# Attention heads in steps of two score tiles, with the keys' low part made by GpSimd

## The chip, the cores and the metric

The kernel runs on one core of one Trainium2 chip. The time is the device time of one execution in microseconds (us), and less is better. Engines are called as in the profile: PE is TensorE (PEld its weight loads), DVE is VectorE, ACT is ScalarE, POOL is GpSimd, and SP is SyncE, whose queue issues the DMAs (SPq).

## The reference, cut to what matters

Four graph layers follow each other on x of 8 batches, 1024 nodes and 64 channels, all in float32. The change touches the attention heads of the third layer alone (8 heads, 8 batches, HID = 128):

```python
def gat_layer(x, graph, W, b):
    h = x @ W
    s = jnp.einsum('bnd,bmd->bnm', h, h) * graph
    s = jnp.where(s == 0.0, NEG_INF, s)
    a = jax.nn.softmax(s, axis=2)
    return jnp.einsum('bnm,bmd->bnd', a, h) + b
heads = jax.vmap(lambda W, b: gat_layer(flow_x, graph, W, b))(Wh, bh)
x = jax.nn.leaky_relu(cat, negative_slope=0.01)      # cat: the heads side by side
out = gat_layer(x, graph, W_out, b_out)
```

## The kernel before, in words

Layers run one after the other. The heads are the function `heads`, from about 430 to 2200 us of the profiled execution. After them `output_attention` does the output layer of the same kind, and it shares the class `Attention`.

`heads` makes 64 passes, one for each batch and head. In a pass the 1024 x 1024 scores are made in 8 tiles of 128 rows by 1024 columns, j = 0 to 7. What the engines do for one tile:

- PE, `scores_by_rows` (L1102): float32 is split into a high and a low float32r part, so a tile is three products, (x high, v high), (x low, v high), (x high, v low), each in two halves of 512 columns that use 64 rows of the array. v = -(x M), the keys, is made once for a pass.
- DVE, `multiply` (L1136): the scores in PSUM times the graph's rows, into `score`, a ring of four tiles. `find_zeros` (L1142) marks zeros in a second tile, and `mask` (L1147) adds them and takes the row minimum. The order is multiply j, mask j-1, find_zeros j.
- ACT, `exponents` (L1160): exp of the tile in place, with its row sums.
- PE, `turn` (L1113): eight 128 x 128 transposes into the two PSUM tiles `turned`.
- ACT, `keep_turned` (L1166): two copies from there into `prob_t`.
- PE, `mix_values` (L1123): after every second tile, eight products of earlier probabilities with the values, into `o_ps`. Four such groups complete one half of 512 columns.

Each pass has further work that goes through one PSUM tile, `misc`, by turns: `make_v` (L1246), the next pass's v; `head_out` (L1253), twice, a half of the previous pass's output times the head's weights; `project` (L1260), that output times its part of W_out. The third of the four head pairs of a batch is "turning": each of its two passes also transposes half of the next but one batch's x (`turn_x`, L1237) and splits it (`split_x` on ACT, `low_x` on DVE at L1464). ACT reads `misc` in `v_part` (v high), `add_bias` (two activations for a half of the output) and `keep_part`. DVE's `low_v` (L1471) makes v low from `misc` and v high. POOL adds up the leaky ReLU (`leaky`) and the projection, and copies weights. The sums' reciprocals (`invert`) go through DRAM by two DMAs of SP (`spread`, L1268) and come back spread over all partitions, for `normalise` (L1477) on DVE.

Each engine runs its own instruction stream in order, written out by hand, with semaphores between them. On PE a step j is scores of tile j+3, turn of tile j, on odd j a group of `mix_values`, and then at j = 0 and 5 `head_out`, at j = 2 `make_v`, at j = 7 `project`. On ACT a step is exponents of tile j+1, then `keep_turned` of tile j. DVE is two to three tiles ahead of `turn`. The loops run over four pairs of batches on PE and over batches elsewhere; within a batch the first two head pairs are a loop and the last two are written out.

## Time and profile before

| | us |
|---|---|
| Time, median of 3 runs | 2622.8 (2617.69 to 2623.33) |
| Profiled execution, its own time | 2620.17 |
| Its span, first to last instruction | 2618.4 |
| Mean granted TensorE clock | 0.969 |

| Engine | Busy us | Share of the span |
|---|---|---|
| PE | 2434.1 | 93% |
| DVE | 2199.7 | 84% |
| ACT | 1866.0 | 71% |
| POOL | 623.6 | 24% |

Busy time is the time in which at least one instruction of the engine runs. Instructions overlap in their pipelines, so the sum of durations is larger, and the ends of matmuls are modelled. What a group of PE instructions takes is therefore read as the distance from its start to the start of the next group.

### The profile page before, as it was taken

The numbers are of one execution on the slowest core, as the hardware profiler recorded it, in microseconds if no ns is written. First come the engines' busy times: TensorE is split into PE (matmuls) and PEld (weight loads), VectorE is DVE, ScalarE is ACT, GpSimd is POOL, SyncE is SP. The second block draws the span as 40 slices with busy tenths as digits, with TensorE's granted clock in tenths as the row PEclk, the third lists the DMA queues.
The fourth block names the chain that finished last, engine by engine and source line by source line (L and its number), as shares of the span: only waits on it lengthen the run. The fifth ranks groups of instructions, "written<-read, shape, count | busy, mean of one in ns | idle before, by whom it ended". The sixth has DMA issues, their size and how long they took to land. (4 is left out here: it accounts for less than half of the span.)

```text
span 2618.4 us, 46424 instructions
## 1 busy us (share of the span) xinstructions
PE 2434.1 (93%) x14465; PEld 1481.0 (57%) x14465; DVE 2199.7 (84%) x3328; ACT 1866.0 (71%) x3477; POOL 623.6 (24%) x674
## 2 busy tenths in 40 slices
PE   4989976999999999999999999999999997999399
PEld 4779964555554554555555555555555553555277
DVE  5247747999999999999989999999999995999622
ACT  4436643888787888888778788878878885888453
POOL 1027822112221211212112121211212112444300
PEclk9989987999999999999999999999999998999699
DMA  4022100000111010100101111010010101000001
GB/s 116 0 41 51 40 13 25 21 17 21 22 20 21 18 25 17 22 21 21 21 18 20 21 22 21 17 22 21 21 21 18 24 18 45 1 0 0 0 1 32
DMA packets 94029, 58.65 MB, mean 22 GB/s; under 512 B 73608, under 2 KB 75152, under 8 KB 93712
## 3 DMA queue, kind: packets, MB, share of 16 engines
q1 hardware_dynamic: 93840, 56.33, 9.7%
q8 instruction: 94, 1.54, 0.3%
q14 instruction: 95, 0.78, 0.1%
HBM read 44.51 MB, written 4.46 MB: 19 GB/s over the span
## 5 line engine op out<-in xcount | busy, mean ns | idle before, releaser
L1162 ACT ACTIVATE scoreh<-scoreh,lowh 128x1024 f32<-128x1024 f32 x513 | 590.9, 1152 | 235.2 <-DVE lowh L1149 213.2
L1139 DVE TENSOR_TENSOR scoreh<-s_psh,adjs 128x1024 f32<-128x1024 f32 x514 | 623.9, 1214 | 44.6 <-PE s_psh L1109 30.4
L1149 DVE CUSTOM_DVE_ANT_0 scoreh<-scoreh,zeroh 128x1024 f32<-128x1024 f32 x513 | 653.3, 1273 | 0.0
L1119 PE MATMUL turnedh<-ident,scoreh 128*128 128x128 f32 x4096 | 563.6, 281 | 17.4 <-ACT prob_th L1172 12.3
L1172 ACT ACTIVATE prob_th<-turnedh 128x512 f32<-128x512 f32 x1024 | 550.7, 591 | 17.4 <-PE turnedh L1119 15.7
L1119 PEld LDWEIGHTS turnedh<-ident,scoreh 128*128 128x128 f32 x4096 | 439.6, 141 | 211.0 <-issue 135.8
L1129 PE MATMUL o_psh<-prob_th,valuesh 128*64 128x512 f32 x2064 | 499.5, 605 | 0.0
L1408 POOL TENSOR_TENSOR cat<-cat,positive 128x512 f32<-128x512 f32 x130 | 167.5, 1288 | 1005.0 <-ACT positive L1361 1005.0
L1144 DVE TENSOR_SCALAR zeroh<-scoreh 128x1024 f32<-128x1024 f32 x514 | 367.1, 714 | 0.1
L1109 PE MATMUL s_psh<-v_hh,xx_hh 64*128 64x512 f32 x1030 | 259.3, 499 | 11.5 <-issue 8.4
L1109 PEld LDWEIGHTS s_psh<-v_hh,xx_hh 64*128 64x128 f32 x1030 | 96.4, 184 | 301.7 <-issue 187.6
L1129 PEld LDWEIGHTS o_psh<-prob_th,valuesh 128*64 128x64 f32 x2064 | 125.4, 136 | 191.4 <-issue 190.5
L1109 PE MATMUL s_psh<-v_hh,xx_lh 64*128 64x512 f32 x1030 | 206.1, 395 | 0.0
L1109 PE MATMUL s_psh<-v_lh,xx_hh 64*128 64x512 f32 x1030 | 205.9, 393 | 0.0
L1257 PE MATMUL misch<-o_norm,w_now 128*128 128x512 f32 x260 | 142.1, 628 | 5.8 <-DVE o_norm L1481 5.8
L811 ACT ACTIVATE w_rows<-prod,emb_t 128x128 f32<-128x128 f32 x256 | 73.0, 368 | 74.4 <-issue 54.2
L1109 PEld LDWEIGHTS s_psh<-v_lh,xx_hh 64*128 64x128 f32 x1030 | 98.5, 186 | 22.6
L397 PE MATMUL turned<-ident,rows 128*128 128x128 f32 x320 | 49.1, 309 | 65.6 <-ACT rows L436 65.6
L1449 POOL CAST m_now<-m_pair 128x256 fp32r (+1 forms) x64 | 49.5, 774 | 242.7 <-PE misch L1251 242.7
L471 DVE TENSOR_TENSOR cols_l<-turned,cols_h 128x512 fp32r<-128x512 f32 x80 | 51.9, 686 | 62.1 <-ACT cols_h L444 62.1
L1109 PEld LDWEIGHTS s_psh<-v_hh,xx_lh 64*128 64x128 f32 x1030 | 98.3, 188 | 0.1
L1359 ACT ACTIVATE cat<-misch,w_now 128x512 f32<-128x512 f32 x130 | 89.7, 690 | 12.1 <-PE misch L1257 6.9
(228 smaller groups left out, 3902.6 us busy)
## 6 DMA issues: line engine op xcount, KB each, us to landing
rinv_rows<-rinv_line SPq DMA_DIRECT2D x129, 256.0 KB, 4.1
node_a<-y SPq DMA_DIRECT2D x21, 256.0 KB, 3.5
adjs<-in_adj SPq DMA_DIRECT2D x8, 512.0 KB, 6.7
rinv_line<-rinvh SPq DMA_DIRECT2D x129, 2.0 KB, 1.4
res<-in_x SPq DMA_DIRECT2D x8, 256.0 KB, 4.9
res_kept<-res SPq DMA_DIRECT2D x8, 256.0 KB, 2.0
res_again<-res_kept SPq DMA_DIRECT2D x1, 2048.0 KB, 7.8
out<-res_again SPq DMA_DIRECT2D x8, 256.0 KB, 2.6
```

The source lines that it names most:

```text
L811: ins = nc.scalar.activation(scaled[:, pair % 2, half, d - DV], late[half][:, :, d - DV], ACT.Copy, scale=emb_t[:, t % 2, dd:dd + 1])
L1109: ins = nc.tensor.matmul(self.s_ps[j % 2][:, half * HN:(half + 1) * HN], x[rows, xx, js], v[rows, slot], start=(n == 0), stop=(n == 2))
L1119: ins = nc.tensor.transpose(self.turned[k][:, m * P:(m + 1) * P], self.score[:, j % 4, c:c + P], ident[:])
L1129: ins = nc.tensor.matmul(self.o_ps[(m % 2) * C:(m % 2 + 1) * C, :], self.values[:, slot, m, :], self.prob_t[:, half, m, :], start=(m < 2), ...
L1139: nc.vector.tensor_tensor(self.score[:, j % 4, :], self.s_ps[j % 2][:], adjs[:, j, :], ALU.mult)\
L1144: nc.vector.tensor_scalar(self.zero[:, j % 2, :], self.score[:, j % 4, :], 0.0, -NEG_INF, ALU.is_equal, ALU.mult).then_inc(self.zero_ok, 1)
L1149: nc.vector.tensor_tensor_reduce(self.score[:, j % 4, :], self.score[:, j % 4, :], self.zero[:, j % 2, :], 1.0, 3.0e38, ALU.add, ALU.min, ...
L1162: nc.scalar.activation(self.score[:, j % 4, :], self.score[:, j % 4, :], ACT.Exp, scale=-1.0, bias=self.low[:, slot, j:j + 1], accum_out=s ...
L1172: nc.scalar.activation(self.prob_t[:, j // 4, 4 * k:4 * k + 4, (j % 4) * P:(j % 4 + 1) * P], self.turned[k][:].rearrange("p (m n) -> p m n ...
L1257: nc.tensor.matmul(misc[:], w_now[:, slot, 0:HID], o_norm[:, half], start=True, stop=True)\
L1359: nc.scalar.activation(cat[:, halves(half)], misc[:], ACT.Identity, bias=w_now[:, slot, HID:HID + 1], scale=SLOPE)
L1408: nc.gpsimd.tensor_tensor(cat[:, halves(half)], cat[:, halves(half)], positive[:], ALU.add)\
```

## The change

PE, ACT and DVE go over the tiles in four steps q of two, j = 2q and j + 1. On PE a step is: turn j, scores of j+4 and of j+5 one behind the other, one use of `misc` (q = 0 `make_v`, q = 1 and 2 `head_out`, q = 3 `project`), turn j+1, and a group of `mix_values`. In turning passes the use at q = 1 is `turn_x`, the two `head_out` come before and behind the second half of step 2, and `project` ends step 3. ACT does `keep_turned` j, exponents j+2, its read of `misc`, `keep_turned` j+1, exponents j+3. DVE is four tiles ahead of `turn` instead of two to three, and waits on odd tiles for the turn of the tile whose place in the ring it writes. `normalise` comes ahead of tiles 4 and 8, `invert` behind tiles 7 and 11, so that `spread` handles both halves of the same pass.

`low_v` leaves DVE. ACT copies `misc` a second time into `v_full`, not rounded to float32r, behind a wait for the previous use of `v_full`; POOL subtracts v high from it. PE waits for POOL's result before it makes the next pass's first scores.

```diff
+    v_full = sb("v_full", [P, HN], ctx=ctx)
...
-    CAT, V, PROJ = (0, 2), 1, 3
+    V, CAT, PROJ = 0, (1, 2), 3
...
             for s in range(2):
                 p = 2 * i + s
-                spread(sp, 1 - s, 1, 2 * p + 1, 2 * p + 1, p + 1)
-                spread(sp, s, 0, 2 * p + 2, 2 * p + 1, p + 1)
-        p = PASSES
-        spread(sp, 1, 1, 2 * p + 1, 2 * p + 1, p + 1)
-        sp.wait_ge(rows_ok[0], 16 * p + 1)
-        sp.wait_ge(rows_ok[1], 16 * p + 16)
+                for half in range(2):
+                    spread(sp, s, half, 2 * p + half + 1, 2 * p + half + 1, p + 1)
+        for half in range(2):
+            sp.wait_ge(rows_ok[half], 16 * PASSES + 1)
...
         make_v(pe, 2, 0, 1)
-        pe.wait_ge(misc_used, 4)
-        for j in range(3):
+        pe.wait_ge(v_ok, 1)
+        for j in range(4):
             att.scores_by_rows(pe, 0, 0, j, j)
         pe.wait_ge(att.start_ok, 5)
...
-                for j in range(T):
-                    g = T * p + j
-                    if j < 5:
-                        att.scores_by_rows(pe, s, c, j + 3, g + 3)
-                    else:
-                        if j == 5:
-                            pe.wait_ge(misc_used, at + V + 2)
-                        att.scores_by_rows(pe, 1 - s, xx_next, j - 5, g + 3)
-                    att.turn(pe, j, g)
-                    for quarter in (j % 4 - 1, j % 4) if j % 2 else ():
-                        if j < 4:
+                for q in range(4):
+                    j = 2 * q
+                    att.turn(pe, j, T * p + j)
+                    for t in (j + 4, j + 5):
+                        if q < 2:
+                            att.scores_by_rows(pe, s, c, t, T * p + t)
+                        else:
+                            if t == T:
+                                pe.wait_ge(v_ok, p + 2)
+                            att.scores_by_rows(pe, 1 - s, xx_next, t - T, T * p + t)
+                    if q == 0:
+                        make_v(pe, at + V, xx_next, p + 2)
+                    elif turning and q == 1:
+                        turn_x(pe, at + V + 1, s, b + 2)
+                    elif turning and q == 2:
+                        head_out(pe, 1 - s, p, at + late(CAT[0], turning), 0)
+                    elif not turning and q == 3:
+                        project(pe, p, at + PROJ, w_now[:, 1 - s, HID + 2:])
+                    elif not turning:
+                        head_out(pe, 1 - s, p, at + CAT[q - 1], q - 1)
+                    att.turn(pe, j + 1, T * p + j + 1)
+                    for quarter in (j % 4, j % 4 + 1):
+                        if q < 2:
                             att.mix_values(pe, 1 - s, 1, quarter, 2 * p, T * p - 1)
                         else:
                             if quarter == 0:
                                 pe.wait_ge(values_ok, p + 1)
                             att.mix_values(pe, s, 0, quarter, 2 * p + 1, T * p + 3)
-                    if j in (0, 5):
-                        head_out(pe, 1 - s, p, at + late(CAT[j // 5], turning), j // 5)
-                    elif j == 2:
-                        make_v(pe, at + V, xx_next, p + 2)
-                    elif j == 3 and turning:
-                        turn_x(pe, at + V + 1, s, b + 2)
-                    if j == 7:
+                    if turning and q == 2:
+                        head_out(pe, 1 - s, p, at + late(CAT[1], turning), 1)
+                    elif turning and q == 3:
                         project(pe, p, at + late(PROJ, turning), w_now[:, 1 - s, HID + 2:])
...
-    def v_part(a, use, slot):
+    def v_part(a, use, slot, taken=None):
         a.wait_ge(misc_ok, use + 1)
-        nc.scalar.activation(att.v_h[:, slot], misc[:], ACT.Copy, scale=-1.0).then_inc(v_high, 1)
+        nc.scalar.activation(att.v_h[:, slot], misc[:], ACT.Copy, scale=-1.0)
+        if taken is not None:
+            wait_apart(a, v_ok, taken)
+        nc.scalar.activation(v_full[:], misc[:], ACT.Copy, scale=-1.0).then_inc(misc_used, 1)
...
-        att.exponents(a, 0, 0, 0)
+        for j in range(2):
+            att.exponents(a, 0, j, j)
...
-                    for j in range(T):
+                    for q in range(4):
+                        j = 2 * q
                         g = T * p + j
-                        if j == 3:
-                            v_part(a, at + V, 1 - s)
-                        if j == 4 and turning:
+                        att.keep_turned(a, j, g, 2 * p + j // 4)
+                        att.exponents(a, s if q < 3 else 1 - s, (j + 2) % T, g + 2)
+                        if q == 0:
+                            v_part(a, at + V, 1 - s, p + 1)
+                        elif turning and q == 1:
                             wait_apart(a, misc_ok, at + V + 2)
                             split_x(a, (b + 1) % 2, s)
-                        if j in (1, 7):
-                            add_bias(a, 1 - s, p, at + late(CAT[j // 7], turning), j // 7)
-                        if j == 2:
+                        elif turning and q == 2:
+                            add_bias(a, 1 - s, p, at + late(CAT[0], turning), 0)
+                        elif not turning and q == 3:
+                            keep_part(a, p, at + PROJ)
+                        elif not turning:
+                            add_bias(a, 1 - s, p, at + CAT[q - 1], q - 1)
+                        att.keep_turned(a, j + 1, g + 1, 2 * p + j // 4)
+                        att.exponents(a, s if q < 3 else 1 - s, (j + 3) % T, g + 3)
+                        if q == 1:
                             nc.scalar.activation(att.values[:, s], act[:, :, b, :], ACT.Copy)\
                                 .then_inc(values_ok, 1)
-                        att.exponents(a, s if j < T - 1 else 1 - s, (j + 1) % T, g + 1)
-                        att.keep_turned(a, j, g, 2 * p + j // 4)
-                    keep_part(a, p, at + late(PROJ, turning))
+                        if turning and q == 2:
+                            add_bias(a, 1 - s, p, at + late(CAT[1], turning), 1)
+                        elif turning and q == 3:
+                            keep_part(a, p, at + late(PROJ, turning))
...
+    def low_v(pool, use, slot):
+
+        wait_apart(pool, misc_used, use + 2)
+        nc.gpsimd.tensor_tensor(att.v_l[:, slot], v_full[:], att.v_h[:, slot].bitcast(F32), ALU.subtract)\
+            .then_inc(v_ok, 1)
...
+        low_v(pool, 2, 0)
...
+                    wait_apart(pool, misc_used, at + 1)
+                    nc.gpsimd.tensor_copy(w_now[:, s], w_heads[:, (2 * i + s) % H, :]).then_inc(w_ok, 1)
+                    slot = (H * b + 2 * i + s + H - 2) // H
+                    nc.gpsimd.tensor_tensor(proj[:, slot, :], proj[:, slot, :], part[:], ALU.add)\
+                        .then_inc(proj_ok, 1)
+                    low_v(pool, at + V, 1 - s)
+                    nc.gpsimd.tensor_copy(m_now[:], m_pair[:, (2 * i + s + 2) % H]).then_inc(m_ok, 1)
+                    leaky(pool, at + late(CAT[0], turning), 0)
+                    if turning and s:
+                        wait_apart(pool, misc_ok, at + V + 2)
+                        stage_x((b + 2) % B)
+                    leaky(pool, at + late(CAT[1], turning), 1)
...
-    def low_v(v, count, slot):
-        v.wait_ge(v_high, count)
-        nc.vector.scalar_tensor_tensor(out=att.v_l[:, slot], in0=misc[:], scalar=-1.0,
-                                       in1=att.v_h[:, slot].bitcast(F32), op0=ALU.mult,
-                                       op1=ALU.subtract).then_inc(misc_used, 1)
...
         v.wait_ge(att.av_ok, 2 * p + half + 1)
-        v.wait_ge(rows_ok[half], 16 * p + (16 if half else 1))
+        v.wait_ge(rows_ok[half], 16 * p + 1)
...
-        low_v(v, 1, 0)
-        for j in range(2):
+        for j in range(4):
             att.multiply(v, j, j)
+            if j:
+                att.mask(v, 0, j - 1, j - 1)
             att.find_zeros(v, j, j)
-        att.mask(v, 0, 0, 0)
         with v.Fori(0, B) as b:
             for i, turning in pairs(v):
                 for s in range(2):
                     p = H * b + 2 * i + s
-                    for j in range(2, T + 2):
+                    for j in range(4, T + 4):
                         g = T * p + j
+                        if j in (4, 8):
+                            normalise(v, p, j // 8)
+                        if j % 2:
+                            v.wait_ge(att.turned_ok, 2 * (g - 4) + 2)
+                        att.multiply(v, j % T, g)
+                        att.mask(v, s if j <= T else 1 - s, (j - 1) % T, g - 1)
+                        att.find_zeros(v, j % T, g)
                         if j == 7 and turning:
                             v.wait_ge(xx_high, 2 * b + s + 3)
                             low_x(v, (b + 1) % 2, s)
-                        if j in (3, 7):
-                            normalise(v, p, j // 7)
-                        if j == 6:
-                            low_v(v, p + 2, 1 - s)
-                        att.multiply(v, j % T, g)
-                        att.mask(v, s if j <= T else 1 - s, (j - 1) % T, g - 1)
-                        att.find_zeros(v, j % T, g)
-                        if j == 2:
-                            att.invert(v, 1 - s, 1, T * p)
-                        if j == 5:
-                            att.invert(v, s, 0, T * p + 4)
+                        if j in (7, 11):
+                            att.invert(v, s, j // 8, T * p + 4 * (j // 8) + 4)
         p = PASSES
-        att.invert(v, 1, 1, T * p)
         for half in range(2):
             normalise(v, p, half)
```

## Rows read from the trace of the kernel before

**Rows 1.** Stretches: length, busy us of PE, PEld, DVE, ACT, POOL; PEclk, DMA, GB/s
```profile
946.78:973.07 26.29, 26.29 (x159) 14.00 (x157) 25.90 (x38) 21.66 (x40) 4.85 (x5) 1.00 0.12 20
999.36:1027.51 28.15, 27.34 (x162) 14.27 (x160) 26.98 (x40) 22.50 (x42) 4.93 (x5) 1.00 0.07 20
1027.51:1055.94 28.43, 27.37 (x162) 14.31 (x161) 27.17 (x40) 22.86 (x42) 6.31 (x7) 1.00 0.11 20
```

**Rows 2.** PE in order of time, last normal pass: start, us, line, out<-in, count
```profile
2160.93 0.50 PE L1109 MATMUL s_psh<-v_hh,xx_hh 64*128 64x512 f32 x2
2161.27 0.39 PE L1109 MATMUL s_psh<-v_hh,xx_lh 64*128 64x512 f32 x2
2161.50 0.40 PE L1109 MATMUL s_psh<-v_lh,xx_hh 64*128 64x512 f32 x2
2161.83 1.09 PE L1119 MATMUL turnedh<-ident,scoreh 128*128 128x128 f32 x8
2162.76 1.02 PE L1257 MATMUL misch<-o_norm,w_now 128*128 128x512 f32 x2
...
2164.61 1.09 PE L1119 MATMUL turnedh<-ident,scoreh 128*128 128x128 f32 x8
2165.63 1.94 PE L1129 MATMUL o_psh<-prob_th,valuesh 128*64 128x512 f32 x8
2167.50 0.50 PE L1109 MATMUL s_psh<-v_hh,xx_hh 64*128 64x512 f32 x2
...
2169.24 0.48 PE L1249 MATMUL misch<-keys_h,m_now 128*128 128x512 f32 x1
...
2170.12 0.52 PE L1109 MATMUL s_psh<-v_hh,xx_hh 64*128 64x512 f32 x2
...
2174.83 1.09 PE L1119 MATMUL turnedh<-ident,scoreh 128*128 128x128 f32 x8
2175.86 0.51 PE L1109 MATMUL s_psh<-v_hh,xx_hh 64*128 64x512 f32 x2
...
2179.65 1.12 PE L1257 MATMUL misch<-o_norm,w_now 128*128 128x512 f32 x2
2180.71 0.50 PE L1109 MATMUL s_psh<-v_hh,xx_hh 64*128 64x512 f32 x2
```

**Rows 3.** PE ahead of the loop, at half clock: two score tiles back to back
```profile
441.34 0.63 PE L1109 MATMUL s_psh<-v_hh,xx_lh 64*128 64x512 f32 x2
441.77 0.63 PE L1109 MATMUL s_psh<-v_lh,xx_hh 64*128 64x512 f32 x2
442.19 0.63 PE L1109 MATMUL s_psh<-v_hh,xx_hh 64*128 64x512 f32 x2
```

**Rows 4.** Groups by line, heads: count | busy, mean ns | idle before, releaser
```profile
L1149 DVE CUSTOM_DVE_ANT_0 scoreh<-scoreh,zeroh 128x1024 f32<-128x1024 f32 x513 | 653.3, 1273 | 0.0
L1473 DVE SCALAR_TENSOR_TENSOR v_lh<-misch,v_hh 128x512 fp32r<-128x512 f32 x65 | 42.5, 654 | 2.4 <-ACT v_hh L1352 2.4
L1352 ACT ACTIVATE v_hh<-misch 128x512 fp32r<-128x512 f32 x64 | 38.3, 599 | 2.9
```

**Rows 5.** Groups by line, output attention (its own low part of the keys)
```profile
L1559 POOL TENSOR_TENSOR v_lo<-g_now,v_ho 128x512 fp32r<-128x512 f32 x10 | 15.8, 1575 | 18.9 <-ACT v_ho L1684 18.9
```

**Rows 6.** In order of time: POOL beside a mask on DVE
```profile
1023.50 1.28 POOL L1408 TENSOR_TENSOR cat<-cat,positive 128x512 f32<-128x512 f32 x1 [1.87 <-ACT positive L1361]
...
1024.38 1.48 DVE L1149 CUSTOM_DVE_ANT_0 scoreh<-scoreh,zeroh 128x1024 f32<-128x1024 f32 x1
```

**Rows 7.** In order of time, second turning pass: [idle before, releaser]
```profile
1034.40 0.69 DVE L1466 TENSOR_TENSOR xx_lh<-misch,xx_hh 128x512 f32 x1 [0.93 <-ACT keys_h L1348]
...
1036.18 1.14 PE L1119 MATMUL turnedh<-ident,scoreh 128*128 128x128 f32 x8 [0.50 <-ACT prob_th L1172]
```

**Rows 8.** DMA issues on the page: count, KB each, us from issue to landing
```profile
rinv_rows<-rinv_line SPq DMA_DIRECT2D x129, 256.0 KB, 4.1
```

More of the change, by code:

```diff
@@ L1425, in _ @@
                     nc.gpsimd.memset(proj[:], 0.0).then_inc(zeroed, 1)
[L1426 to L1427 removed]
+                    for half in range(2):
+                        nc.gpsimd.memset(rinv_rows[:, half], 1.0).then_inc(rows_ok[half], 1)
                     nc.gpsimd.tensor_copy(w_now[:, 1], w_heads[:, H - 1, :]).then_inc(w_ok, 1)
[L1429 removed]
+                    pool.wait_ge(zeroed, 1)
                     with pool.Fori(0, B) as b:
```

26 lines of the change are left out of this document (2 added, 24 removed).

## The prediction

> **What bounds the kernel now.** I read the page's slices first. The heads fill two thirds of the span, and in them PE and DVE both stand at 9 tenths. So the busy times of single passes come next: three stretches, each from one pass's `make_v` to the next one's [rows 1]. In the first, a normal pass, PE is busy for all 26.29 us and DVE for 25.90; ACT has 21.66 and POOL 4.85. 48 of the 64 passes are of this kind. The other two are the turning passes, of 28.15 and 28.43 us, and there are 16. In them PE is idle for 0.8 to 1.1 us and DVE for 1.2. PE is the bound of a normal pass and DVE stands 0.4 us behind it, so a gain needs both. In a turning pass it is the order that costs: DVE's `low_x` waits 0.93 us for ACT's split, and the turn behind it waits for ACT in its turn [rows 7].
>
> Since PE never rests in a normal pass, only cheaper issue can shorten it. PE in order of time shows the price of each group, from its start to the next group's start [rows 2]: scores 0.90 (in steps of 0.34, 0.23 and 0.33), a turn 1.02 ahead of a mix and 1.03 ahead of scores, but 0.93 ahead of `head_out`; a mix 1.87; `make_v` 0.88; `head_out` behind a mix 1.06. The inner step of the scores is 0.23, so a score tile pays some 0.1 us on coming in and 0.1 on going out. The turn pays 0.09 less where the next group uses the whole array as it does (`head_out`).
>
> **PE under the change.** A step of two tiles has its two score tiles together. Whether the seam between them is free is shown once, ahead of the loop at half clock: the steps are 0.43 within a tile and 0.42 across the seam [rows 3]. So the pair costs 0.34 + 0.23 + 0.23 and then 0.23 + 0.23 + 0.33, 1.59 instead of 1.80. With `make_v` and `head_out` now ahead of a turn, each takes the 0.09 off that the turn shows: 0.79 and 0.97. `project` is half of a mix group with a change of shape on both sides: between 0.94 (half of 1.87) and 1.06; I take 1.0. The steps are then
> q = 0: 1.03 + 1.59 + 0.79 + 1.02 + 1.87 = 6.30;
> q = 1 and 2: 1.03 + 1.59 + 0.97 + 1.02 + 1.87 = 6.48 each;
> q = 3: 1.03 + 1.59 + 1.0 + 1.02 + 1.87 = 6.51.
> Together 25.77, or 0.52 less than 26.29. If a turn behind `make_v` or `head_out` comes in more cheaply too, it is 25.5; if the seam costs the full 0.2 four times it is 26.5.
>
> **DVE.** `low_v` leaves: 0.65 us [rows 4], of which some 0.05 overlapped its neighbours, so 25.90 - 0.6 = 25.3. The price is on POOL: the same subtraction in the output attention takes 1.58 us there, held up by DVE at times [rows 5], and a POOL add 1.28. POOL beside DVE isn't free. A mask ran 1.48 us with an add beside it, against a mean of 1.27 [rows 4, 6]; the add had 0.40 us left when the mask began, and the mask lost 0.2 to 0.3. The new subtraction can cost DVE nothing (beside a multiply), 0.3 (as in that row) or, all of it beside masks, 0.6 and more. I take 0.2: it starts when ACT's second copy is done, by the phases below at about 5 us of step 0, while DVE begins a multiply. DVE then needs 25.5 a pass, under PE's 25.8.
>
> **ACT.** The second copy costs 0.60 [rows 4], so 22.3 of 25.8 us; the idle 3.5 us hide it. Its wait is for POOL's subtraction of the pass before, 20 us old. Queued behind it are `keep_turned` and exponents, for which PE waits; without that cover they would lose POOL's 1.3 to 1.6.
>
> **Do the waits fit?** Times from the start of turn j, by the prices above: scores j+4 at 1.03, j+5 at 1.8, the `misc` use at 2.6, turn j+1 at 3.6, mix at 4.6, next step at 6.5. DVE can multiply tile j+4 when its last product is done, 0.57 + 0.40 behind its start [rows 2], at 2.0. A tile costs it about 3.0 with its share of POOL's disturbance, so it asks for tile j+5 at 5.0. The new wait there is for turn j+1, done at 3.6 + 1.09 = 4.7. It is hidden by 0.3 us; behind a late turn are the multiply, the mask and with them the exponents. DVE ends the step at 8.0, or 8.7 with `normalise`, and the next multiply is due at 8.5: late by 0.2 in two of four steps, made good in the others. PE feels it only if the multiply of tile j+3 isn't done when scores j+5 want its PSUM at 1.8. It is done at -0.3, which leaves 2.1 us. ACT reads `misc` from 3.6 to 4.8 and has both `keep_turned` done by 5.8, and turn j+2 wants the first tile at 6.5: a cover of 0.7, the thinnest. Exponents run two tiles ahead, which leaves the turn 3 us.
>
> The low keys are due at the first next scores, 14 us into the pass. POOL has them by 7 in spite of the weight copy and projection add queued ahead of it; behind it are the next weights and `leaky`, whose result `project` wants at 22. On SP the reciprocals of half 0 leave DVE at about 14.5; two DMAs, the longer of 4.1 us [rows 8], end by 21, and `normalise` wants them at 27. Half 1 follows half 0 in the queue with the same distance. These edits, the changed starts of the counters and `zeroed` cost nothing.
>
> **Turning passes.** PE: 25.8 plus four transposes, half a turn, 0.5 to 0.6: 26.4. DVE: 27.1 - 0.6 + 0.2 = 26.7, so DVE is the bound. Its wait for the split goes: `turn_x` is at 9.1 and ACT through by 11.1, and DVE comes to `low_x` at 14.3. Late next is PE: `low_x` frees `misc` at 15.6, and `head_out` wants it at 15.5. I take 0.4 us for such meetings: 27.1 instead of the mean of 28.29 (bounds 26.7 and 28.3).
>
> **Sum.** 48 x 0.5 = 24 and 16 x 1.2 = 19. Ahead of the loop DVE does two tiles more but the first turn waits for the exponents as before: nothing, within 2 us. At the end, the last reciprocals are inverted after tile 11, about 3 us later against the turn, of which the earlier mix hides most: 1 lost. The stalls at the batches' loop ends stay (a deeper ring may save up to 4). So 42 less: 2620.2 - 42 = 2578 in the profiled execution's own time (1.8 over its span, 2.6 under the median of the runs). Against that median it is 2581; I say 2579.
>
> **The rivals.**
> A, the forecast: 2565 to 2590. Chance 0.57.
> B, the seam isn't free at full clock, where a step has less room to load weights. For it: rows 3 are at half clock. Against it: the inner step also loads weights, and is 0.23. Normal passes then gain nothing and turning ones 19: 2601. Chance 0.13, of which 0.03 within 0.2%.
> C, POOL costs DVE 0.6 a pass: DVE 25.9, a normal pass 25.95 (16 gained) and a turning one 27.5 (13 gained): 2591. Chance 0.10.
> D, on the slower side: POOL's subtraction locks DVE out for its whole length, since `mask` reads both its inputs from SBUF and so do they share the way in. DVE has 25.3 + 1.58 = 26.9, which decides from the point where the loss passes 1.0 a pass (25.3 + 1.0 = 26.3); 48 x 0.6 = 29 lost. A turning pass has 26.5 + 1.58 + 0.4 = 28.5, 3 lost: 2652. Against it: the row shows 0.2 to 0.3 for 0.40 of overlap, and multiplies don't seem to suffer. Chance 0.06.
> E, the wait for turn j+1 ties DVE to PE, so that it never makes good its two `normalise` of 0.7: 27.1 in a normal pass, 38 lost, turning ones as now: 2659. It needs turn j+1 to be done later than 5.0. Chance 0.04.
> F, both engines at their lower ends, 25.5 and 26.7: 38 + 26 gained, 2556. Chance 0.10.
>
> Of D the Trainium skill (SBUF — State Buffer, "Who interferes with whom") says that a VectorE instruction with two SBUF inputs contends with a GpSimd one that reads SBUF, and that in VectorE's 2-port modes whoever issues first holds the shared ports for the whole instruction. With a hold of 1.58 us a pass the time would be D's; the trace agrees on the contention, not on its length, as the mask lost less than the overlap of 0.40.
>
> **How the numbers follow.** The time is A's. Faster by over 0.2% (5 us, about what a measurement of this kernel can tell from no change): 0.57 + 0.10 + 0.10 + 0.10 = 0.87. Within: 0.03. Slower: 0.06 + 0.04 = 0.10. The range of 2554 to 2610 takes in A, B but for its upper end, C and most of F, and leaves out about 0.16.
>
> **What would show it.** In the profile after: two score tiles 1.59 apart in all, first start to the next group's start (A) or 1.8 (B); normal passes of 25.8 and turning ones of 27.1 in the stretches; DVE busy 25.3 to 25.7 a pass (A), 25.9 (C) or all of 26.9 (D), and the mean of `mask` near 1.27 or well over it; multiplies that wait for PE's turn on odd tiles in E. PE idle in normal passes ahead of turns, with ACT's `keep_turned` as releaser, would prove my 0.7 us of cover wrong, and a score tile waiting for the low keys my order of POOL.

## The result, and the profile after

The changed kernel takes 2604.86 us (median of 5 runs, 2600.04 to 2607.8) against 2622.8 before (5 runs, 2617.69 to 2623.49): a ratio of 0.9932, 95% interval 0.9917 to 0.9948. It is faster by 18 us where 42 were forecast. The profiled executions went from 2620.17 to 2604.96 us, their spans from 2618.4 to 2603.2, 15.2 less; the sums below are made against these 15.2.

Three stretches of the kernel after, each from one `make_v` to the next, in the columns of [rows 1]: a normal pass, then the pair of turning passes.

```profile
940.64:966.22 25.58, 25.58 (x158) 14.51 (x156) 25.28 (x37) 21.91 (x41) 7.29 (x6) 1.00 0.08 21
991.80:1018.26 26.46, 25.95 (x162) 15.12 (x160) 26.43 (x36) 21.87 (x42) 6.95 (x5) 1.00 0.11 21
1018.26:1048.98 30.72, 27.88 (x162) 15.84 (x160) 29.31 (x44) 23.95 (x43) 12.35 (x10) 0.94 0.09 18
```

The normal pass is 0.7 us shorter than before, more than was forecast. The first turning pass too is better than the forecast mean of 27.1, though DVE is busy in all of it. The second is 2.3 longer than before: DVE is busy for 2.1 us more than in the same pass of before although `low_v` has left it, and the granted clock falls to 0.94.

The groups that answer to [rows 4] and [rows 5] (count | busy, mean ns | idle before), and the group that grew, `find_zeros` on L1144:

```profile
L1149 DVE CUSTOM_DVE_ANT_0 scoreh<-scoreh,zeroh 128x1024 f32<-128x1024 f32 x515 | 651.2, 1264 | 0.0
L1144 DVE TENSOR_SCALAR zeroh<-scoreh 128x1024 f32<-128x1024 f32 x516 | 414.1, 803 | 0.0
L1434 POOL TENSOR_TENSOR v_lh<-v_full,v_hh 128x512 fp32r<-128x512 f32 x65 | 105.0, 1616 | 268.8 <-ACT v_full L1361 268.8
L1258 PE MATMUL misch<-o_norm,w_now 128*128 128x512 f32 x260 | 148.5, 654 | 29.8 <-DVE keys_l L1488 19.2
```

`mask` (L1149), which I had watched, is even a little faster than before. `find_zeros` is not: its mean within the heads is 803 ns now, and in the kernel before it was 714:

```profile
L1144 DVE TENSOR_SCALAR zeroh<-scoreh 128x1024 f32<-128x1024 f32 x514 | 367.1, 714 | 0.1
```

And PE has a new wait, 19.2 us over the run, for `low_x` ahead of `head_out`.

PE in order of time in a normal pass, two score tiles with what follows them:

```profile
945.30 0.49 PE L1109 MATMUL s_psh<-v_hh,xx_hh 64*128 64x512 f32 x2
945.63 0.39 PE L1109 MATMUL s_psh<-v_hh,xx_lh 64*128 64x512 f32 x2
945.86 0.40 PE L1109 MATMUL s_psh<-v_lh,xx_hh 64*128 64x512 f32 x2
946.10 0.39 PE L1109 MATMUL s_psh<-v_hh,xx_hh 64*128 64x512 f32 x2
946.33 0.39 PE L1109 MATMUL s_psh<-v_hh,xx_lh 64*128 64x512 f32 x2
946.56 0.40 PE L1109 MATMUL s_psh<-v_lh,xx_hh 64*128 64x512 f32 x2
946.88 1.13 PE L1258 MATMUL misch<-o_norm,w_now 128*128 128x512 f32 x2
947.85 1.04 PE L1119 MATMUL turnedh<-ident,scoreh 128*128 128x128 f32 x8
```

From 945.30 to 946.88 the pair takes 1.58, the step across the seam 0.24 (945.86 to 946.10): the seam is free at full clock. `head_out` takes 0.97.

**Where the 15.2 us come from.** `make_v` to `make_v` over the whole trace, 63 intervals, and what lies ahead of the first and behind the last (the place of `make_v` is 4.8 us earlier in its pass now, which is taken out of both ends):

| part | forecast | measured |
|---|---|---|
| 24 normal passes inside the batches (26.29 to 25.58) | -12 | -17.0 |
| 23 other normal passes (at the batches' ends, and behind a turning pair) | -12 | -8.3 |
| 16 turning passes (28.30 to 28.38 in the mean) | -19 | +1.3 |
| start | 0 | +4.9 |
| end | +1 | +3.8 |
| sum | -42 | -15.2 (the rounded rows give -15.3) |

The miss is 26.8 us. The turning passes make 20 of it, the passes behind the turning pairs 7 and the two ends 8; against them, the plain passes gave 5 beyond the forecast and the passes at the batches' ends 3. Of the pair, the first is 26.4 in every batch. The second is 30.7 in six batches and 29.1 in two, and in those two the pass behind it is 29.2 or 30.8 instead of 25.6.

**Inside the second turning pass**, rows of DVE, POOL and PE in order of time:

```profile
1020.66 2.43 POOL L1434 TENSOR_TENSOR v_lh<-v_full,v_hh 128x512 fp32r<-128x512 f32 x1 [0.51 <-ACT v_full L1361]
1020.74 1.20 DVE L1149 CUSTOM_DVE_ANT_0 scoreh<-scoreh,zeroh 128x1024 f32<-128x1024 f32 x1
...
1021.88 1.76 DVE L1144 TENSOR_SCALAR zeroh<-scoreh 128x1024 f32<-128x1024 f32 x1
...
1024.83 0.50 PE L1109 MATMUL s_psh<-v_hh,xx_hh 64*128 64x512 f32 x2 [0.95 <-DVE scoreh L1139]
...
1033.64 1.93 PE L1258 MATMUL misch<-o_norm,w_now 128*128 128x512 f32 x2 [1.90 <-DVE keys_l L1488]
...
1035.36 1.91 PE L1119 MATMUL turnedh<-ident,scoreh 128*128 128x128 f32 x8
```

The new subtraction comes as a mask begins. The mask runs its normal 1.20 to 1021.94, and POOL takes 1.15 behind that, to 1023.09: 2.43 in all instead of 1.28. `find_zeros`, next on DVE, takes 1.76 instead of 0.68, and ends 0.55 behind POOL. So POOL waited for the mask, and then DVE for POOL. DVE came into this pass late already: two more such cases, at 1007.4 and 1011.4 behind the `leaky` adds, lie in the first turning pass, where DVE got through 36 instructions in the stretch above instead of the 39 of e8 below. With 1.08 us more, its next products are late for PE's second tile (0.95), and `low_x` is late for `head_out` (1.90). Behind that wait PE runs at 1.2 instead of 2.4 GHz: 1.93 for a `head_out` and 1.91 for a turn, which take 1.13 and 1.04 at full clock. The two waits and the 1.7 lost in these two groups come to 4.5; the pass is 4.2 longer than that of e8.

The two batches whose second turning pass takes 29.1 have the same waits in it, to 0.03 us, and POOL's subtraction starts at the same place. What differs is the clock behind the second wait. In one of the two, the `head_out` behind that wait, and below it the whole pass and the next one:

```profile
1673.03 1.12 PE L1258 MATMUL misch<-o_norm,w_now 128*128 128x512 f32 x2 [1.89 <-DVE keys_l L1488]
```

```profile
1657.65:1686.78 29.13, 26.29 (x162) 14.89 (x160) 29.05 (x39) 22.94 (x42) 11.08 (x9) 1.00 0.11 19
1686.78:1715.93 29.15, 26.16 (x157) 14.35 (x155) 28.95 (x42) 22.91 (x42) 9.41 (x8) 1.00 0.11 20
```

At full clock this pass is 1.6 shorter, but the pass behind it starts with DVE still late, has waits of 1.31 and 1.52 of its own and is 3.6 longer. The two together take 56.3 where the clock falls and 58.3 where it doesn't (60.0 in the other batch, where it falls in the second of them). So over the two passes this fall of the clock costs nothing; DVE makes up its lateness in it.

In the normal pass the same subtraction costs nothing, and `leaky` costs a mask 0.3:

```profile
942.88 1.46 POOL L1434 TENSOR_TENSOR v_lh<-v_full,v_hh 128x512 fp32r<-128x512 f32 x1 [4.92 <-ACT v_full L1361]
943.12 1.21 DVE L1139 TENSOR_TENSOR scoreh<-s_psh,adjs 128x1024 f32<-128x1024 f32 x1
...
949.46 1.28 POOL L1428 TENSOR_TENSOR cat<-cat,positive 128x512 f32<-128x512 f32 x1 [3.74 <-ACT positive L1370]
...
950.32 1.50 DVE L1149 CUSTOM_DVE_ANT_0 scoreh<-scoreh,zeroh 128x1024 f32<-128x1024 f32 x1
```

The multiply beside it (943.12), which reads one of its inputs from PSUM, takes its usual 1.21. The mask at 950.32 begins with 0.42 us of POOL's add left and takes 0.29 more than 1.21.

**One rule for these.** A mask or `find_zeros` that begins while POOL runs is longer by what is left of POOL's instruction, less 0.13 us. (A mask that begins within 0.08 us of POOL's start can still go first, as the one at 1020.74 does.) In this row 0.42 - 0.13 = 0.29; for `find_zeros` at 1021.88, 1.21 - 0.13 = 1.08. The row on which I priced POOL says it as well [rows 6]: the add ends at 1024.78, 0.40 behind the start of the mask, which took 1.48, so 0.27 more than the 1.21 that a mask takes alone. I had compared with the mean of 1.27, which has such cases in it, and read a partial loss from a whole one. Over the trace of before 203 masks begin beside a running POOL instruction: 196 lose its rest less some 0.13 us (0.12 to 0.18), and the other 7, which begin within 0.03 us of POOL's start, lose nothing. The 93 multiplies lose at most 0.02. Of 97 `find_zeros` 81 keep to the rule; 15, beside one POOL instruction of the output attention (L1569), lose 0.8 less than it says, and one waits for two memsets. By the Trainium skill (SBUF — State Buffer, "Who interferes with whom") the ports shared by VectorE and GpSimd are an exclusive lock, which in VectorE's 2-port modes whoever issues first holds for the whole instruction, and an instruction of VectorE with at most one SBUF input outside these modes doesn't contend. The trace agrees with both halves within the heads, and the whole length, which the prediction had disputed, shows for `mask` (two SBUF inputs) as for `find_zeros`.

**The start** of the heads:

```profile
449.29 3.94 POOL L1452 MEMSET proj<- 128x4608 f32 x1
...
449.89 4.82 DVE L1144 TENSOR_SCALAR zeroh<-scoreh 128x1024 f32<-128x1024 f32 x1
...
453.17 0.99 POOL L1454 MEMSET rinv_rows<- 128x512 f32 x2
```

One `find_zeros` waits for two memsets, to 454.16, and ends 0.55 behind them: 4.27 - 0.13 = 4.14 longer than its 0.68. The first turn is only 0.9 later than before, but from there to the first `make_v` another 4.0 are lost.

**The end.** PE's last mixes:

```profile
2170.44 5.34 PE L1129 MATMUL o_psh<-prob_th,valuesh 128*64 128x512 f32 x16 [2.10 <-DVE o_norm L1495]
```

They wait 2.10 us for the last-but-one `normalise`, which DVE issues behind tile 11, and then take 5.34 at 1.2 GHz in part; before, they followed at once and took 3.65. The wait stands in every run of the new order, the fall of the clock not: in e3 below the same mixes wait as long and take 3.65. So 2.1 of the 3.8 are the order's and 1.7 the clock's. In the kernel before:

```profile
2187.36 3.65 PE L1129 MATMUL o_psh<-prob_th,valuesh 128*64 128x512 f32 x16
```

In e3:

```profile
2158.66 3.65 PE L1129 MATMUL o_psh<-prob_th,valuesh 128*64 128x512 f32 x16 [2.11 <-DVE o_norm L1490]
```

### The profile page after: what moved, and what is told of

Its sections match the earlier page's. It is cut to its first block and busy times, and to the rows that moved or that the text cites. A ratio compares the mean times of both kernels' runs of the same rounds, so it can differ in the third digit from the quotient of the medians.

```text
span 2603.2 us, 47011 instructions
## 1 busy us (share of the span) xinstructions
PE 2395.7 (92%) x14471; PEld 1522.9 (59%) x14471; DVE 2204.2 (85%) x3270; ACT 1884.3 (72%) x3544; POOL 798.9 (31%) x739
## 5 line engine op out<-in xcount | busy, mean ns | idle before, releaser
L1119 PEld LDWEIGHTS turnedh<-ident,scoreh 128*128 128x128 f32 x4096 | 461.5, 142 | 324.3 <-issue 169.4
L1149 DVE CUSTOM_DVE_ANT_0 scoreh<-scoreh,zeroh 128x1024 f32<-128x1024 f32 x515 | 651.2, 1264 | 0.0
L1119 PE MATMUL turnedh<-ident,scoreh 128*128 128x128 f32 x4096 | 555.6, 279 | 6.8 <-issue 3.7
L1129 PE MATMUL o_psh<-prob_th,valuesh 128*64 128x512 f32 x2064 | 506.0, 612 | 2.1 <-DVE o_norm L1495 2.1
L1144 DVE TENSOR_SCALAR zeroh<-scoreh 128x1024 f32<-128x1024 f32 x516 | 414.1, 803 | 0.0
L1428 POOL TENSOR_TENSOR cat<-cat,positive 128x512 f32<-128x512 f32 x130 | 176.4, 1357 | 667.3 <-ACT positive L1370 667.3
L1109 PE MATMUL s_psh<-v_hh,xx_hh 64*128 64x512 f32 x1032 | 235.0, 452 | 21.2 <-DVE scoreh L1139 18.5
L1434 POOL TENSOR_TENSOR v_lh<-v_full,v_hh 128x512 fp32r<-128x512 f32 x65 | 105.0, 1616 | 268.8 <-ACT v_full L1361 268.8
L1258 PE MATMUL misch<-o_norm,w_now 128*128 128x512 f32 x260 | 148.5, 654 | 29.8 <-DVE keys_l L1488 19.2
L1463 POOL COPY w_now<-w_heads 128x194 f32 (+1 forms) x64 | 49.0, 765 | 285.9 <-ACT part L1376 285.9
L1162 ACT ACTIVATION_READ_ACCUMULATOR scoreh<-scoreh,lowh 128x1 f32 x514 | 106.6, 207 | 0.0
```

The costliest lines, as they stand in the source:

```text
L1109: ins = nc.tensor.matmul(self.s_ps[j % 2][:, half * HN:(half + 1) * HN], x[rows, xx, js], v[rows, slot], start=(n == 0), stop=(n == 2))
L1119: ins = nc.tensor.transpose(self.turned[k][:, m * P:(m + 1) * P], self.score[:, j % 4, c:c + P], ident[:])
L1129: ins = nc.tensor.matmul(self.o_ps[(m % 2) * C:(m % 2 + 1) * C, :], self.values[:, slot, m, :], self.prob_t[:, half, m, :], start=(m < 2), ...
L1144: nc.vector.tensor_scalar(self.zero[:, j % 2, :], self.score[:, j % 4, :], 0.0, -NEG_INF, ALU.is_equal, ALU.mult).then_inc(self.zero_ok, 1)
L1149: nc.vector.tensor_tensor_reduce(self.score[:, j % 4, :], self.score[:, j % 4, :], self.zero[:, j % 2, :], 1.0, 3.0e38, ALU.add, ALU.min, ...
L1162: nc.scalar.activation(self.score[:, j % 4, :], self.score[:, j % 4, :], ACT.Exp, scale=-1.0, bias=self.low[:, slot, j:j + 1], accum_out=s ...
```

## The experiments

My theory after the result: the order by pairs is worth what was forecast or more, and is eaten by POOL instructions, the new subtraction and the old `leaky` adds, that fall on masks in the turning passes. Rivals: PE's new wait for `low_x` is a fault of the order itself, and moving the subtraction to POOL is what helped. Medians are given with their ratio to the kernel before, run on the same chip (its medians there were 2620.0 to 2620.7). The change was measured beside a kernel before of 2622.8, so a difference from the change is uncertain by some 3 us. "Long" means a `find_zeros` over 1.5 us in the passes of the heads (what lies ahead of the loop is left out); before has 1, after 41, of which 32 lie in the turning passes.

**e4_old_order_pool**: the kernel before, with the subtraction on POOL as in the change, in the old order.

```diff
-    nc.scalar.activation(att.v_h[:, slot], misc[:], ACT.Copy, scale=-1.0).then_inc(v_high, 1)
+    nc.scalar.activation(att.v_h[:, slot], misc[:], ACT.Copy, scale=-1.0)
+    if taken is not None:
+        wait_apart(a, v_ok, taken)
+    nc.scalar.activation(v_full[:], misc[:], ACT.Copy, scale=-1.0).then_inc(misc_used, 1)
...
-                        if j == 6:
-                            low_v(v, p + 2, 1 - s)
```

> The kernel before with its order, but low_v done by GpSimd from v_full as in the changed kernel. Theory O: normal passes stay at 26.29, for PE's own sequence is the bound; turning passes 28.0 to 28.3; total 2614 to 2624. Rival (the gain of normal passes is DVE's, from the subtraction that left it): normal passes 25.6 to 25.9, total 2590 to 2602.

2625.93 us, 1.0024 (1.0014 to 1.0033): 6 us slower, just above what was expected. The stretches that answer to [rows 1]:

```profile
982.98:1009.26 26.28, 26.28 (x158) 13.98 (x157) 25.30 (x37) 22.17 (x41) 6.77 (x6) 1.00 0.11 21
1009.26:1037.41 28.15, 27.33 (x162) 14.28 (x161) 26.39 (x39) 22.90 (x43) 6.78 (x6) 1.00 0.10 20
1037.41:1065.85 28.44, 27.37 (x162) 14.30 (x161) 26.60 (x39) 23.25 (x43) 7.95 (x8) 1.00 0.07 20
```

DVE sheds its 0.6 in each (25.90 to 25.30, 26.98 to 26.39), and no pass gets shorter: a normal pass is PE's, and a turning pass is set by its waits. The 63 intervals together are even 3.2 shorter than before, by smaller stalls at the batches' ends. What makes the run slower is its start: the first `make_v` comes at 468.94 instead of 460.76, behind a `find_zeros` beside the same memsets as in the change:

```profile
449.27 6.03 DVE L1144 TENSOR_SCALAR zeroh<-scoreh 128x1024 f32<-128x1024 f32 x1
```

**e3_low_v_on_dve**: the change, but the subtraction stays on DVE, ahead of tile 6.

```diff
-                                low_v(pool, at + V, 1 - s)
+                                wait_apart(pool, misc_ok, at + V + 1)
...
+                                    if j == 6:
+                                        low_v(v, p + 2, 1 - s)
```

> The changed kernel's order, but low_v is back on DVE, ahead of tile 6, from misc, without v_full. Theory O (the gain of normal passes is PE's, from score tiles side by side): PE needs 25.58 and DVE 25.9 at least, so normal passes take 25.9 to 26.0 and not the 26.29 of before. Theory K for the turning passes: without the subtraction on GpSimd no find_zeros of about 1.75 us stands in the second turning pass, its pair takes 55 to 56.5. Theory L: DVE has 0.6 us a pass more ahead of low_x, the wait of head_out grows to 2.5 us, the pair takes 58 or more. Total 2595 to 2602 by K, 2612 to 2622 by L.

2591.02 us, 0.9894 (0.9878 to 0.9911): 14 us faster than the change. A normal pass is 25.70, the turning pair 26.92 and 28.84, and the start comes 5.5 earlier. So the order makes the gain, and the move to POOL takes part of it back. Of the 15.0 between the two spans, 5.5 stand at the start, 7.8 in the first passes of the batches (26.5 in the mean for 27.5) and 3.1 behind the last `make_v`; the turning pair and the pass behind it take 83.2 for 83.4. There the subtraction costs as much on DVE as on POOL. The plain passes take back 3. The pair's 55.8 is as theory K has it, but not its reason, that no long ones would stand there: 32 are left, all in the turning passes and from `leaky`:

```profile
1000.39 1.48 POOL L1424 TENSOR_TENSOR cat<-cat,positive 128x512 f32<-128x512 f32 x1 [13.60 <-ACT positive L1366]
...
1000.62 1.79 DVE L1144 TENSOR_SCALAR zeroh<-scoreh 128x1024 f32<-128x1024 f32 x1
```

The add began within a mask, ended at 1001.87, and `find_zeros` took 1.25 - 0.13 = 1.12 more than alone. So the new order makes the old POOL work collide, too: before, the same adds gave no long one in these passes. Masks and `find_zeros` lose 2.5 and 2.3 us to POOL in the two turning passes here and in the change alike, against 0.65 and 0.73 before.

**e1_low_x_early**: the change, with `low_x` ahead of tile 7's multiply instead of behind it.

```diff
                     for j in range(4, T + 4):
+                        if j == 7 and turning:
+                            v.wait_ge(xx_high, 2 * b + s + 3)
+                            low_x(v, (b + 1) % 2, s)
...
-                        if j == 7 and turning:
-                            v.wait_ge(xx_high, 2 * b + s + 3)
-                            low_x(v, (b + 1) % 2, s)
```

> The changed kernel with one edit: in turning passes DVE's low_x comes ahead of tile 7 instead of behind it. Theory L (low_x holds misc too long): in the changed kernel head_out waits 1.9 us for low_x in the second turning pass of each batch and PE falls to half clock behind it, so the pair of turning passes takes 26.44 + 30.7 = 57.1 us. With low_x some 3 us earlier the wait and the half clock go: the pair takes 53.5 to 54.5, 8 x 3 = 24 less, 2578 to 2585 in all. Theory K (GpSimd locks DVE out, DVE is the bound of the turning passes whatever the order): moving low_x moves the lateness only, the pair stays at 56 or more, 2596 to 2605.

2614.84 us, 0.9986 (0.9976 to 0.9996): 10 us slower than the change, outside both forecasts. The pair takes 26.3 and 29.2, so 55.4, between the two as well. The wait for `low_x` is gone and PE waits for products instead; the pass behind the pair, 26.7 in the mean of the change, is now 29.8:

```profile
1021.10 2.42 POOL L1434 TENSOR_TENSOR v_lh<-v_full,v_hh 128x512 fp32r<-128x512 f32 x1 [0.50 <-ACT v_full L1361]
...
1025.25 0.50 PE L1109 MATMUL s_psh<-v_hh,xx_hh 64*128 64x512 f32 x2 [1.10 <-DVE scoreh L1139]
...
1036.98 1.75 DVE L1144 TENSOR_SCALAR zeroh<-scoreh 128x1024 f32<-128x1024 f32 x1
...
1039.79 2.30 DVE L1149 CUSTOM_DVE_ANT_0 scoreh<-scoreh,zeroh 128x1024 f32<-128x1024 f32 x1
```

So the wait for `low_x` was where DVE's lateness showed, not its cause: the pair gains 1.3 us in the mean and the pass behind it loses 3.1. The shift also moved POOL's adds onto other masks: 48 long ones, and 16 masks over 2 us where the change has 3.

**e2_memsets_first**: the change, with POOL's memsets ahead of the loop put before its first subtraction. `stage_x` and the weight copy that stood before the memsets come behind it, without their own waits.

```diff
-                    low_v(pool, 2, 0)
...
                     for half in range(2):
                         nc.gpsimd.memset(rinv_rows[:, half], 1.0).then_inc(rows_ok[half], 1)
...
+                    low_v(pool, 2, 0)
```

> The changed kernel with one edit: ahead of the loop GpSimd does its memsets of values, probabilities, part and proj before the first low_v, for which it waits 10 us anyway, instead of behind it. In the changed kernel the second find_zeros ahead of the loop lasts 4.8 us beside the memset of proj, against 0.68 alone. Theory S (the start is lost there): find_zeros back at about 0.7 us, the first steady pass 4 us earlier, 2599 to 2602. Rival (the start is set by the exponents' table load and PE's half clock): within 1 us of the changed kernel, 2604.

2602.97 us, 0.9939 (0.9918 to 0.996), not to be told from the change. The first `make_v` comes at 456.52 instead of 460.89, and the `find_zeros` is back at 0.68, so 4.4 us of the start are shown to be the memset's. But the 63 intervals took 1688.4 instead of 1684.4, and the start's gain was given back there. Half of these 4 us stand in the turning passes and the passes behind them, as the clock falls behind the wait of 1.90 in five batches instead of six. The other half stands in the first passes of the batches.

**e8_short_gpsimd**: the change, with `low_v` and both `leaky` adds of a turning pass cut to 8 of 512 columns, which leaves the rest of that work out. The two `leaky` calls get the same argument.

```diff
-                                low_v(pool, at + V, 1 - s)
+                                low_v(pool, at + V, 1 - s, 8 if turning else HN)
```

> The changed kernel, with low_v and the two leaky adds of GpSimd done on 8 of their 512 columns in turning passes, which leaves the rest of the low keys and of the leaky ReLU of these passes out. Theory K: no long find_zeros in turning passes but beside stage_x, the pair takes 52.5 to 54.5 instead of 57.1, 2578 to 2588 in all. Theory L: the wait for low_x stays at 1.9 us and the pair at 56 or more, 2600.

2564.79 us, 0.9791 (0.9771 to 0.981), below both forecasts; the pair, 53.0, is where theory K has it, and so are the long ones (none in turning passes). The turning pair:

```profile
982.25:1008.68 26.43, 25.93 (x161) 15.03 (x160) 25.87 (x39) 22.82 (x43) 3.09 (x6) 1.00 0.09 21
1008.68:1035.24 26.56, 25.93 (x161) 15.04 (x159) 26.03 (x39) 23.05 (x43) 5.25 (x9) 1.00 0.09 21
```

Nothing of the order, nor of what DVE, ACT or PE do, was touched, and the second pass fell from 30.7 to 26.56 at full clock, with DVE busy 26.03 instead of 29.31. The 40 us by which this beats the change are the price of these POOL instructions, their lateness and the clock's fall included.

**e7_gpsimd_in_mask**: the change, with POOL's subtraction made to wait for a multiply, so that it starts within the mask behind it in every pass.

```diff
+                                wait_apart(pool, att.s_used, T * p + 8)
                                 low_v(pool, at + V, 1 - s)
```

> The changed kernel with the opposite edit, the suspected cost put into every pass: low_v waits on GpSimd until the multiply of tile 5 has ended, so that it is issued while the mask of tile 4 runs. Theory K: find_zeros of tile 5 takes about 1.75 us in every pass, DVE's 25.3 us of a normal pass become 26.3 and its period 26.2 to 26.5 instead of 25.58; 48 x 0.75 = 36 more, 2630 to 2648. Rival (contention costs what overlaps, 0.2 to 0.3, as the row before the change suggested): periods stay at 25.6, 2604 to 2612.

2638.56 us, 1.0072 (1.005 to 1.0095): slower than the kernel before. A normal pass is 26.0, less than I had expected, as PE's 25.6 hide part of it; 89 long ones:

```profile
978.87 2.02 POOL L1434 TENSOR_TENSOR v_lh<-v_full,v_hh 128x512 fp32r<-128x512 f32 x1 [6.64 <-DVE scoreh L1139]
...
978.52 1.21 DVE L1149 CUSTOM_DVE_ANT_0 scoreh<-scoreh,zeroh 128x1024 f32<-128x1024 f32 x1
...
979.66 1.79 DVE L1144 TENSOR_SCALAR zeroh<-scoreh 128x1024 f32<-128x1024 f32 x1
```

One subtraction, with nothing changed but when it starts, costs `find_zeros` of a normal pass 1.1 us here and nothing in the change.

**e5_gpsimd_behind_zeros**: the change, with POOL's instructions released by a `find_zeros`, so that they start beside a multiply.

```diff
+                                wait_apart(pool, att.zero_ok, T * p + 5)
                                 low_v(pool, at + V, 1 - s)
...
+                                if turning:
+                                    wait_apart(pool, att.zero_ok, T * p + 9)
                                 leaky(pool, at + late(CAT[0], turning), 0)
+                                if turning:
+                                    wait_apart(pool, att.zero_ok, T * p + 10)
+                                leaky(pool, at + late(CAT[1], turning), 1)
```

`stage_x` moves behind the second `leaky` and waits for T * p + 11.

> The changed kernel, with GpSimd's work moved out of DVE's masks: low_v waits for find_zeros of tile 4 in every pass, and in turning passes the two leaky adds wait for find_zeros of tiles 8 and 9, stage_x for that of tile 10 and behind both. Theory K (a GpSimd instruction that is issued while a mask runs waits for it and then holds find_zeros back for its whole length, 1.08 us, and this makes DVE the bound of the turning passes): the 41 find_zeros of over 1.5 us go, the turning passes take 26.2 to 27 each instead of 26.44 + 30.7, the batch's other passes stay at 25.58; 8 x 4 less, 2568 to 2580. Theory L (low_x holds misc, and DVE's own work is the bound): pair of turning passes still at 56 or more, 2598 to 2606. A cost that both leave open: GpSimd's adds are 1 to 2 us later, which no engine waits for.

2585.26 us, 0.9871 (0.9855 to 0.9888): 20 us faster than the change, by a few waits on POOL, but 5 above the forecast. The turning pair is 26.7 and 27.1, about as forecast, the pass behind it 27.4 instead of 25.6, with 12 long ones left (8 of them in that pass).

The waits don't make POOL's work free. An add that starts beside a multiply outlasts it, and the mask behind pays the rest, 0.37 us instead of the 1.08 of a lock within a mask:

```profile
1029.47 1.28 POOL L1428 TENSOR_TENSOR cat<-cat,positive 128x512 f32<-128x512 f32 x1 [11.69 <-DVE zeroh L1144]
...
1030.25 1.58 DVE L1149 CUSTOM_DVE_ANT_0 scoreh<-scoreh,zeroh 128x1024 f32<-128x1024 f32 x1
```

Masks and `find_zeros` lose 81 us to POOL over the 63 intervals, against 85 in the change. But in the two turning passes they lose 1.4 and 1.7 instead of 2.5 and 2.3, and the plain passes, which lose 0.92 for 0.77, have DVE time over.

**e6_dve_low_v_waits**: e3 and e5 together, so that the subtraction is on DVE; the next weights' copy waits in every pass, the adds and `stage_x` in turning ones.

```diff
                                 wait_apart(pool, misc_ok, at + V + 1)
+                                wait_apart(pool, att.zero_ok, T * p + 5)
```

> The new order with low_v on DVE (as in e3, 2591), and the same waits on GpSimd as in e5 (there is no low_v on GpSimd; its copy of the next weights waits for find_zeros of tile 4 instead). Theory K: e3's 32 long find_zeros stand in its turning passes, two in each, 35 us of DVE in all; without them the turning pair goes from 26.92 + 28.84 and 27.42 behind it to 27 + 27 and 25.7, 8 x 3.5 = 28 less than e3: 2558 to 2568. Rival (DVE's own work, low_v 0.6 and low_x 1.2 in a turning pass, is the bound): DVE needs 25.7 + 1.3 = 27 a turning pass, so at most 1 us of the pair goes beyond that, 2580 to 2590.

2565.31 us, 0.9796 (0.978 to 0.9813): 39 us faster than the change, 55 faster than before. No long ones. Of the 39, e3 had 14; the other 26 come from tying the starts of the old POOL work. A normal pass, the turning pair and the pass behind it:

```profile
948.66:974.24 25.58, 25.58 (x157) 14.50 (x156) 25.31 (x38) 21.43 (x40) 4.94 (x5) 1.00 0.12 21
974.24:1000.97 26.73, 25.93 (x162) 15.04 (x160) 26.72 (x40) 22.36 (x42) 4.71 (x5) 1.00 0.09 21
1000.97:1028.12 27.15, 26.04 (x161) 15.04 (x160) 27.07 (x39) 22.60 (x42) 6.36 (x8) 1.00 0.11 20
1028.12:1054.42 26.30, 25.71 (x157) 14.50 (x156) 26.09 (x39) 21.72 (x40) 6.03 (x6) 1.00 0.12 22
```

With the subtraction on DVE a normal pass still has DVE at 25.31, as much as with it on POOL: masks and `find_zeros` lose 0.3 us to POOL in it, for 0.8 in the change.

**e9_waits_low_x_early**: e6 with e1's edit.

> The best kernel so far (e6: new order, low_v on DVE, GpSimd behind find_zeros, 2565), with the edit of e1: low_x ahead of tile 7 instead of behind it. In e6 PE still waits 0.9 us for low_x in each turning pass (14.7 us, 16 times). Theory K alone (with the long find_zeros gone, DVE has time to spare and the wait for misc is what is left): the turning passes go from 26.7 + 27.1 to 26.0 to 26.5 each, 6 to 12 us less, 2553 to 2560. Rival (low_x ahead of tile 7 only delays that tile's scores and exponents by the 1.2 us it takes, as in e1): within 3 us of e6 or slower.

2563.16 us, 0.9782 (0.9765 to 0.9798): the same as e6 within what can be told, as its rival has it. The pair is 26.41 and 27.25 with DVE busy for 26.41 and 27.21: DVE is the bound there, and a shorter wait of PE is worth nothing.

**e10_waits_memsets**: e5 with e2's edit.

> The changed kernel as it is (low_v on GpSimd) with the edits of e2 and e5 together. By theories K and S they add: e5's 2585 less the 4 us that the start lost beside the memset of proj, 2579 to 2583. If the start only shifts the phase at which GpSimd's instructions meet the masks, as e2's loop suggested (4 us longer than the changed kernel's), the sum is 2585 or more.

2582.4 us, 0.9856 (0.984 to 0.9872), 3 less than e5, as expected. The first `make_v` is at 455.64 instead of 460.02, and the intervals keep their length (1666.4 against 1665.6), so the loop doesn't give the gain back as in e2. (The end is 1.9 longer, in the output layer, which the edit doesn't touch.)

## Why the prediction was wrong

The sign was right and the time lies in the range, but less than half of the gain came. By its steps:

- **PE under the change**: right in its mechanism, and a little small. The seam is free (1.58 for 1.59), `head_out` is 0.97 as forecast, `project` 1.01 for 1.0. A turn behind `make_v` or `head_out` is 0.97 and not 1.02, the cheaper entry that the text left open at 25.5; the pass is 25.58 for 25.77.
- **DVE in a normal pass**: 25.28 for 25.5. What `low_v` takes away is right (25.30 in e4).
- **The waits**: DVE waited for PE's turn 1.0 us in the whole run, so E is refuted. No turn of a normal pass waited for ACT, and no score tile for the low keys.
- **The price of POOL beside DVE, 0.2 a pass**: this is the step that failed, in two ways. Its size came from a misread row. And it priced the new subtraction alone, as if POOL's old instructions kept their phase in a new order. Summed over the 63 intervals (a mask over 1.21, a `find_zeros` over 0.68), the two lose 48 us to POOL in the kernel before, 61 in e3 (the new order with the subtraction on DVE), 85 in the change and 33 in e6. So the order added 13, and the subtraction 25, more than half of the 42 that it takes off DVE [rows 4]. A plain normal pass loses only 0.03 more than before (0.77 for 0.74), so there 0.2 was too much. A turning pass, where DVE is the bound, loses 1.9 and 1.5 more than before (2.5 and 2.3 for 0.65 and 0.73), with two locks of about 1.08 in each, and 0.2 was forecast. Of these 32 locks 24 are the old adds', and e3 has 32 such. Most of the subtraction's share falls into the first passes of the batches and those behind the turning pairs. C had a loss of this size, 0.6 a pass, but spread evenly. D had the mechanism, a lock for the whole instruction, and I set it aside by the same row; its 2652 assumed a lock in every pass, and e7 comes nearest to that with 2638.6.
- **The turning passes, 27.1**: of the 0.4 for meetings, I had priced `low_x` and `head_out` as 0.1 late (15.6 against 15.5). `low_x` was 1.90 late, because DVE had been locked three times by then, twice in the pass before. With the long ones gone the mean of the pair is 26.9 (e5, e6) with DVE busy throughout, and with hardly any of POOL's work beside it 26.5 (e8): the step was sound but for the contention. The pass behind the pair inherits the lateness in two batches, which no term had.
- **Start, 0**: +4.9, of which e2 shows 4.4 to be one `find_zeros` behind a memset. I had counted DVE's tiles ahead of the loop, and not what POOL does beside them.
- **End, +1**: +3.8. The mixes that should have hidden the last `normalise` were those that waited for it, 2.1 us in every run of the new order; the other 1.7 are the clock behind that wait.
- **The sum**: it gives 2581 against the median, and the text says 2579. The plain passes and the batches' ends gave 8 us more than was forecast and hid that much of the miss.

What stays open: why the clock falls behind the wait of 1.90 us in six batches and not in two, with the same waits ahead of it. And no run undid the order's wait at the end.

## What to carry to other kernels

Price work moved to GpSimd by where it starts, not by a mean: beside a VectorE instruction that reads PSUM it was free until that one ended, and issued within one that reads two SBUF tensors it cost the next instruction up to 1.12 us, nearly its own 1.28. A row of overlap is to be compared with the duration of the instruction alone, never with a mean that has such overlaps in it. When an order is rewritten, the old GpSimd work changes its phase too: tie its starts to the instruction of VectorE behind which they cost least, above all in the passes that VectorE bounds, and keep cheap work on VectorE where the lock costs as much as the work. A wait that one pass shows may be lateness from the pass before, so a fix is judged by the sum of both.

## What the runs showed of the hardware

- A lock between the two engines can go through three instructions: mask on DVE, then POOL, then `find_zeros`. The POOL subtraction reads as 2.43 us and `find_zeros` as 1.76, where alone they take 1.28 and 0.68. The mean of POOL's group (1616 ns) shows the locks only as a rise.
- A memset, which reads nothing, holds `find_zeros` as well (0.68 to 4.82 us beside memsets of 3.94 and 0.99).
- Of two score tiles back to back, the second pays nothing to begin, and each change of group between the shapes 64*128 and 128*128 costs some 0.1 us: 0.33 for the first step and 0.32 for the last, 0.23 between.
- PE's wait of 1.90 us was followed by a stretch at 1.2 GHz, the two groups at 1033.64 and 1035.36, after which a `head_out` took 1.13 again. It was so in six of the eight batches of the change; in the other two the same wait left the clock at 1.00. The wait of 2.1 us at the end was followed by 1.2 GHz in the change (5.34 for the mixes) and not in e3 (3.65). In e5, e6 and e8, where the turning passes have no wait of over 1.2 us, their granted clock is 1.00.
